# A two-layer graph network: gate products at steps 3, 5, 7 and 9, and probability copies ahead of the exps

### What is the reference?

```python
h = jnp.maximum(_layernorm(x), 0.0)
q, k, v = heads(h @ Wq + bq), heads(h @ Wk + bk), heads(h @ Wv + bv)
probs = softmax(q @ k.T / sqrt(64) + where(adj, 0, -9e15))
x = x + (probs @ v) @ Wf + bf                       # layer 0
f = jnp.maximum(_layernorm(x), 0.0)
h = f @ W                                           # 12 heads of 32
attn = leaky(tanh(h) @ w_src + (tanh(h) @ w_dst).T)
o = elu(softmax(where(adj, attn, -999)) @ h + b)
gate = sigmoid(f @ H_w.T + H_b)
x = x + gate * o + (1 - gate) * f                   # layer 1
```

### Which lines change?

The gate products go from steps 2, 3, 4, 5 to steps 3, 5, 7, 9, and VectorE's addition of the bias behind the factors of its step. The products still read `hT` at step 9, so the context chunks `cT` get another place, the space of `qT` and `kT`. ScalarE copies the transposed probabilities to `probsT` ahead of the exps of the same step. At step 4 the transpose of the maxima stands ahead of the scores, and `top` right behind them. The PSUM banks of layer 1 follow the new order.

```diff
-H_STEPS, GATE_STEPS = ((0, 0, 1, 1), (2, 3, 4, 5))
+H_STEPS, GATE_STEPS = ((0, 0, 1, 1), (3, 5, 7, 9))
...
-        layer1 += [("dT", 0)] * (s == TOP_STEP)
+        layer1 += [("dT", 0), ("top", 0)] * (s == TOP_STEP)
         layer1 += [("h", t) for t in at(H_STEPS, s)] + [("gate", t) for t in at(GATE_STEPS, s)]
-        layer1 += [("top", 0)] * (s == TOP_STEP)
-    layer1 += [("sT", 0)]
+        layer1 += [("sT", 0)] * (s == S_STEP)
...
+    shared = nc.sbuf_base
     qT, kT, v_sb = sb("qT", [P, KC, W]), sb("kT", [P, KC, W]), sb("v_sb", [P, T, H])
+    cT_hi = nc.alloc_sbuf_tensor_at("cT_hi", [P, KC, W], F32R, offset=shared)
+    cT_lo = nc.alloc_sbuf_tensor_at("cT_lo", [P, KC, W], F32R, offset=shared + KC * W * 4)
...
-    cT_hi, cT_lo = hT_hi, hT_lo
...
         for s in range(STEPS):
-            if p0 is not None and s % 2 == 0 and s // 2 < HEADS2:
-                scores(s // 2)
             if p1 is not None and s == TOP_STEP:
...
                 nc.tensor.transpose(bank_of("dT", 0)[:, 0:P], dmax2[:, :], ident[:, :]).then_inc(use1.sem, 1)
+            if p0 is not None and s % 2 == 0 and s // 2 < HEADS2:
+                scores(s // 2)
+            if p1 is not None and s == TOP_STEP:
...
+                nc.tensor.matmul(bank_of("top", 0)[:, 0:2 * AH], ones[:, :], top_diag[:, :],
+                                 start=True, stop=True).then_inc(use1.sem, 1)
```

On VectorE, the reduction to `top_c` and `top_diag` moves ahead of `nmax` in step 4, and the gate's addition from behind the normalising of `probs` to behind the factors `G`. On ScalarE the loop below moves, unchanged, from behind the copies of `h` to ahead of the exps:

```diff
+            for n in (s - 2, s - 1) if p0 is not None and s % 2 == 0 and 0 < s // 2 <= HEADS2 else ():
+                act.wait_ge(use0.sem, use0.upto(p0, filled("PT", n)))
...
+                nc.scalar.activation(probsT[:, n % 4, :, :].rearrange("p k q -> p (k q)"), o[:, :], ACT.Copy).then_inc(pt_done.sem, 1)
             if p0 is not None and s % 2 == 0 and s < UNITS:
                 for n in (s, s + 1):
```

More of the change, by code:

```diff
@@ L353, in project_T, with project @@
         return chunk_product(o[:, :], c, w_hi[name][:, c, seg(k)], w_lo[name][:, c, seg(k)], hT_hi[:, c, :], hT_lo[:, c, :])
-    def project(o, name, t, c):
-        return chunk_product(o[:, 0:H], c, hT_hi[:, c, seg(t)], hT_lo[:, c, seg(t)], w_hi[name][:, c, :], w_lo[name][:, c, :])
+    def project(o, name, t, c, hi=hT_hi, lo=hT_lo):
+        return chunk_product(o[:, 0:H], c, hi[:, c, seg(t)], lo[:, c, seg(t)], w_hi[name][:, c, :], w_lo[name][:, c, :])
     def tensor_body(pe, p0, p1, p2):
@@ L511, in tensor_body @@
                 nc.tensor.transpose(bank_of("dT", 0)[:, 0:P], dmax2[:, :], ident[:, :]).then_inc(use1.sem, 1)
+            if p0 is not None and s % 2 == 0 and s // 2 < HEADS2:
+                scores(s // 2)
+            if p1 is not None and s == TOP_STEP:
+                if used_before(p1, "top", 0):
+                    pe.wait_ge(*reader_done(p1, "top", 0))
+                pe.wait_ge(diag_done.sem, diag_done.upto(p1, 1))
+                nc.tensor.matmul(bank_of("top", 0)[:, 0:2 * AH], ones[:, :], top_diag[:, :],
+                                 start=True, stop=True).then_inc(use1.sem, 1)
             for what, name, t in [("h", "W1", t) for t in at(H_STEPS, s)] + [("gate", "Hw", t) for t in at(GATE_STEPS, s)]:
@@ L521, in tensor_body @@
                     last.then_inc(use1.sem, 1)
[L522 to L527, removed]
             if p0 is not None and s % 2 == 0 and 0 < s // 2 <= HEADS2:
@@ L549, in output @@
             for c in chunks:
-                last = project(bank_of("D", t), "Wf", t, c)
+                last = project(bank_of("D", t), "Wf", t, c, cT_hi, cT_lo)
             return last
@@ L719, in vector_body @@
                 acc_leave(q, p1)
+            if p1 is not None and s == TOP_STEP:
+                dve.wait_ge(use1.sem, use1.upto(p1, filled("dT", 0)))
+                chain_d1.link(dve, nc.vector.tensor_reduce(top_c[:, :], bank_of("dT", 0)[:, 0:P], AX.X, ALU.max), p1)
+                nc.vector.tensor_scalar(top_diag[:, :], ident[:, 0:2 * AH], top_c[:, 0:1], None,
+                                        ALU.mult).then_inc(diag_done.sem, 1)
             if p0 is not None and s % 2 == 0 and s < UNITS:
@@ L736, in vector_body @@
                                             ALU.mult).then_inc(pn1_done.sem, 1)
[L737 to L745, removed]
             for t in at(SD_STEPS, s) if p1 is not None else ():
@@ L781, in vector_body @@
                 nc.vector.tensor_copy(G[:, t % 2, 1, :, OD:E1], e_leak[:, t, :].unsqueeze(2)).then_inc(g1_done.sem, 1)
+            for t in at(GATE_STEPS, s) if p1 is not None else ():
+                dve.wait_ge(use1.sem, use1.upto(p1, filled("gate", t)))
+                o = bank_of("gate", t)
+                nc.vector.tensor_tensor(gl[:, t, :], o[:, 0:H], Hb_b[:, :], ALU.add).then_inc(gl_done.sem, 1)
             if p1 is not None and 0 <= s - FIRST < EARLY:
@@ L886, in scalar_body @@
                                          scale=rinv[:, n % 4, 0:1]).then_inc(pn0_done.sem, 1)
+            for n in (s - 2, s - 1) if p0 is not None and s % 2 == 0 and 0 < s // 2 <= HEADS2 else ():
+                act.wait_ge(use0.sem, use0.upto(p0, filled("PT", n)))
+                o = bank_of("PT", n)
+                if n >= 4:
+                    act.wait_ge(pv_done.sem, pv_done.upto(p0, n // 2 - 1))
+                elif due(p0 - 1, HEADS2):
+                    act.wait_ge(pv_done.sem, pv_done.upto(p0 - 1, HEADS2 - 1 + n // 2))
+                nc.scalar.activation(probsT[:, n % 4, :, :].rearrange("p k q -> p (k q)"), o[:, :], ACT.Copy).then_inc(pt_done.sem, 1)
             if p0 is not None and s % 2 == 0 and s < UNITS:
@@ L909, in scalar_body @@
                 nc.scalar.activation(h1[:, t, :, :].rearrange(flat), o[:, 0:H], ACT.Copy).then_inc(h1_done.sem, 1)
[L910 to L917, removed]
             if p1 is not None and s == PREPARE + 1:
```

### What did one profiled run look like?

How to read it: one execution, slowest core, us unless ns; L and a number is a source line. 1 busy time by engine, 2 the same in 40 slices (tenths; PEclk the granted TensorE clock), 3 DMA queues, 4 the chain that set the end, 5 groups by cost and what they waited for, 6 DMA issues and landing times.

```text
span 1645.6 us, 34964 instructions
## 1 busy us (share of the span) xinstructions
PE 1377.1 (84%) x11872; PEld 1104.0 (67%) x11920; DVE 1233.9 (75%) x3048; ACT 908.0 (55%) x2183; POOL 726.2 (44%) x799
## 2 busy tenths in 40 slices
PE   5688988979898897979979797997979889797654
PEld 4375866758577675857768585775858677585553
DVE  3237877878688787778878777887877788677877
ACT  4457374664737566373755637465573746547241
POOL 4024543635344363444536344453534445344454
PEclk9799998999899998999999899999989999799877
DMA  5000000101001010100101000010100001000000
GB/s 154 1 26 2 23 23 2 46 1 34 11 2 43 0 45 0 32 13 0 45 0 45 0 22 22 0 45 0 45 0 22 22 0 45 0 23 0 1 20 20
DMA packets 37645, 34.28 MB, mean 21 GB/s; under 512 B 18400, under 2 KB 37600, under 8 KB 37600
## 3 DMA queue, kind: packets, MB, share of 16 engines
q1 hardware_dynamic: 37600, 33.71, 6.8%
HBM read 21.12 MB, written 12.58 MB: 20 GB/s over the span
## 4 chain that ended last, share of the span: by engine, by line
issue 31%; PE 24%; POOL 18%; DVE 13%; ACT 12%; DMA 1%; POOLq 0%; SPq 0%; ACTq 0%; DVEq 0%
ACT probs L896 5%; PE bank L347 4%; PE bank L420 4%; PE bank L349 3%; PE bank L348 3%; PE bank L451 3%; DVE Mp L603 3%; POOL part L964 3%; ACT probsT L917 3%; POOL xb L999 3%; POOL hy L1019 3%; POOL h L970 2%; POOL h L993 2%; DVE nmax L724 1%; PE bank L434 1%
## 5 line engine op out<-in xcount | busy, mean ns | idle before, releaser
L603 DVE SCALAR_TENSOR_TENSOR Mp<-bank,d_neg,adj_n 128x256 bf16<-128x256 f32 x768 | 317.8, 476 | 64.8 <-PE bank L367 63.4
L896 ACT ACTIVATE probs<-bank,nmax 128x256 f32<-128x256 f32 x384 | 176.4, 473 | 167.7 <-DVE nmax L724 167.7
L1032 POOL TENSOR_TENSOR X<-G,X 128x792 bf16<-128x792 f32 x64 | 109.5, 1711 | 281.1 <-ACT X L926 280.9
L451 PE MATMUL bank<-probsT,v_sb 128*64 128x256 f32 x768 | 130.2, 469 | 114.1 <-ACT probsT L917 114.1
L724 DVE TENSOR_REDUCE nmax<-bank 128x2 f32<-128x512 f32 x192 | 123.3, 684 | 101.8 <-PE bank L420 101.7
L398 PE MATMUL bank<-X,Mp 128*128 128x66 bf16 x4608 | 189.7, 202 | 4.4 <-DVE Mp L603 4.4
L398 PEld LDWEIGHTS bank<-X,Mp 128*128 128x128 bf16 x4608 | 181.7, 103 | 12.2 <-DVE Mp L603 4.7
L451 PEld LDWEIGHTS bank<-probsT,v_sb 128*64 128x64 f32 x768 | 55.8, 160 | 152.5 <-ACT probsT L917 86.6
L964 POOL TENSOR_TENSOR part<-part 128x198 f32<-128x198 f32 x128 | 75.5, 612 | 168.0 <-DVE part L624 168.0
L367 PE MATMUL bank<-sT,sel 128*128 128x256 bf16 x384 | 80.9, 295 | 63.0 <-DVE Mp L603 56.6
L420 PE MATMUL bank<-kT,qT 64*128 64x256 f32 x768 | 121.7, 440 | 0.0
(11 more groups left out here) (149 smaller groups left out, 3975.4 us busy)
## 6 DMA issues: line engine op xcount, KB each, us to landing
x_sb<-in_x SPq DMA_DIRECT2D x16, 768.0 KB, 4.7
out<-hy SPq DMA_DIRECT2D x32, 384.0 KB, 2.4
adj_u<-in_adj SPq DMA_DIRECT2D x16, 128.0 KB, 4.5
adjT_u<-in_adjT SPq DMA_DIRECT2D x16, 128.0 KB, 2.4
y<-in_Wq SPq DMA_DIRECT2D x1, 576.0 KB, 5.9
hr<-in_Wk SPq DMA_DIRECT2D x1, 576.0 KB, 10.2
hy<-in_Wv SPq DMA_DIRECT2D x1, 576.0 KB, 9.9
gl<-in_Wf SPq DMA_DIRECT2D x1, 576.0 KB, 10.8
```

The costliest lines, as they stand in the source:

```text
L451: last = nc.tensor.matmul(ctx[side * HD:(side + 1) * HD, g * NODES:(g + 1) * NODES], v_sb[:, 2 * g + k, head * HD:(head + 1) * HD], probsT ...
L603: last = nc.vector.scalar_tensor_tensor(Mp[:, n % 2, k, j, :], o[:, k * NODES:(k + 1) * NODES], d_neg[:, t, head + k:head + k + 1], adj_n[ ...
L896: nc.scalar.activation(probs[:, n % 4, q, :], o[:, q * NODES:(q + 1) * NODES], ACT.Exp, bias=nmax[:, n % 4, q:q + 1], accum_out=rsum[:, n ...
L1032: nc.gpsimd.tensor_tensor(X[:, t, 2, :, :, :].rearrange(f3), G[:, t % 2, :, :, :].rearrange(f3), X[:, t, 1, :, :, :].rearrange(f3), ALU.su ...
```

### How fast was the old version?

| | |
|---|---|
| median of 3 runs | 1645.91 us (1641.17 to 1647.62) |
| the profiled execution: time, span | 1647.56 us, 1645.6 us |
| PE, DVE busy | 1377.1 us (84%), 1233.9 us (75%) |
| ACT, POOL busy | 908.0 us (55%), 726.2 us (44%) |
| granted TensorE clock, mean | 0.932 |
| one body, from the exps at 705.25 us to those at 799.72 us | 94.5 us |
| of the window from 724 to 737 us (13 us): PE, DVE, ACT busy | 7.26, 9.27, 11.21 us |

### Faster or slower?

Slower: a run takes 2.8% more time than it did.

The changed kernel took 1689.66 us (median of 4 runs, 1688.71 to 1690.12) against 1643.54 us (median of 4) for the kernel before: ratio 1.028, 95% interval 1.025 to 1.0311. It is slower by 46 us. In the profiled execution the span is 1686.8 us.

A forecast was written before the change was run, and what follows sets the result against it. It took ScalarE to become the loop in place of TensorE's wait, with VectorE nearly full behind its first `Mp`. Some 15 pairs at 0.65 us saved 10 us, giving 1636 us, between 1614 and 1656.

The forecast's parts named there:

- TensorE's wait before the context product goes almost entirely: Steps 4 to 9: context starts about 1.1 us after the transposes instead of 2.8; gate products fill part of the rest.
- ScalarE becomes the loop, its exps late at step 4 and even with before at step 10: Exps, behind copies and transposes, about 1 us later at step 2, nearly 2 at step 4, level with before at step 10.
- Nearly 2 us late at step 4: Step 4: exps begin nearly 2 us later than before, as the maximum transpose now stands ahead of the scores.
- The first neighbours 0.6 us earlier: VectorE's first `Mp` begins about 0.6 us earlier than 738.44; most of this reaches the end of the pair.
- 15 x 0.65 = 10 us: Whole kernel: some 15 pairs, each gaining 0.65 us, save 10 us in total.
- The way to the other side: Delay of steps 2 and 4 not made up by step 10: first `Mp` 0.7 us later, about 1656 us; slower given 0.23.

### Why was the prediction wrong?

**The main cause.** ScalarE's copies of the transposed probabilities, put ahead of the exps (ScalarE's exponentials for the softmax), made the kernel slower. With only that order put back the changed kernel took 1623.0 us instead of 1689.7; with only that order put into the kernel before, this took 1685.8 us instead of 1645.5. Per body, one turn of the pipeline, the order costs 5.16 us (100.70 to 95.54), through two waits:

- By step 4, 3.2 us (exps at 18.72 us after the body's first, 15.53 with the copies behind), 0.9 us of it by step 2. The exps now stand behind the copies and these behind TensorE's transposes. At step 4 TensorE, which now transposes layer 1's maxima ahead of the scores, first waits 2.78 us for VectorE to make them. The scores and transposes behind them run at a lower clock, ScalarE waits 2.50 us for the first transposes, and the exps begin at 727.67 us, 1.3 us behind VectorE's last maximum of their scores (726.42). With the copies behind the exps, TensorE's wait for the maxima is gone in all bodies but the last. With only the transpose of the maxima put back behind the scores the kernel took 1663.5 us.
- From step 4 to step 10, 1.8 us (22.8 against 21.0 us). ScalarE's second conversion of a tile's factors (into `X`) now follows the exps directly, so GpSimd's subtraction of that tile starts about 1 us earlier against VectorE's work. It falls on VectorE's 12-element copy for the next tile's factors (`G`), which takes 1.67 us instead of 0.17 at steps 7 and 9. ScalarE waits 1.5 us for it in each turn of two steps.

Holding GpSimd's subtraction back until VectorE's small copies are made, with the transpose of the maxima also behind the scores again, brought 1585.7 us with the copies still ahead. That the overlap costs time is shown by this; what the hold is worth with the maxima's transpose left ahead was not run, so the split of the loss rests on the timelines. How much of those 1585.7 us the order itself gives or takes is open too, since the hold was not run with the copies behind.

**Point by point.**

- *TensorE's wait before the context product goes almost entirely.* Half right: the page's idle time ahead of these products fell from 114.1 to 57.2 us. The waits for the maxima, 44.3 us, took most of what was won. And the context product was to begin about 1.1 us behind the transposes; at step 9 it began 3.6 us behind them (739.46 to 743.07), because ScalarE, held by the small copy, came to the copies only at 741.87.
- *ScalarE becomes the loop, its exps late at step 4 and even with before at step 10.* That it becomes the loop is right. The failed step is "even with before at step 10": the exps were 4.3 us late at step 4 and still 4.1 us late at step 10, where the loop was to have made the delay up. The term that was wrong is the turn of the loop, two steps: it took 7.6 us, because the small copy in it took 1.67 us. The prediction does not print its price of a turn; at the 0.17 us that the kernel before shows for the copy at steps 7 and 9 there is time to catch up. With the overlap gone (and the maxima's transpose put back) the turn took 6.1 us, and exps that were 1.2 us late at step 4 were 1.3 us early at step 10. The kernel before itself shows the overlap, at step 11, where the same copy takes 1.68 us. The prediction has no term for it at the steps whose order on ScalarE the change moves.
- *Nearly 2 us late at step 4.* The mechanism was right and the size wrong: 4.3 us in the mean. The prediction has no term for the clock: behind the wait the scores took 2.03 us instead of 1.13 and the transposes 1.59 instead of 1.09, together 1.4 us. With that transpose put back, the exps were 1.2 us late.
- *The first neighbours 0.6 us earlier, and 15 x 0.65 = 10 us.* They came 4.5 us later (39.14 against 34.63 us after the body's first exp, in the mean).
- *The way to the other side,* the rival that the prediction named, that the delay of steps 2 and 4 is not made up by step 10, is what happened, at 3.5 us a body instead of the 0.7 that I gave it.
- The body that I compared with, 94.5 us, was one of the short ones: the 13 before average 97.20 us. Bodies with the same work took 94.5 us at a granted clock of 0.98 and 100.0 us at 0.91.

The rest of the change was worth having: spread gates and step 4 as changed, with the copies behind the exps, took 1623.0 us, 0.9893 times before (0.9859 to 0.9927).

### What carries over to other kernels?

Moving one operation in an engine's order moves every later one against the other engines: look for the operations that this brings to run at the same time, above all on VectorE and GpSimd, and price them by a row where they already overlap, not by one where they don't. An operation put ahead inherits all waits of its input: ask what stands in front of that input's producer. A busy time of ten times the usual, ending with another engine's operation, is a wait that no idle column shows.

### What did the runs show of the hardware?

A VectorE operation of 12 elements per partition took 1.67 us instead of 0.17 whenever it began during GpSimd's subtraction, as a copy and as a maximum of an operand in SBUF with itself alike, and ended within 0.05 us of it: 46 of the 64 copies of the changed kernel, 16 of those before, none with the subtraction held. The first copy of each body took 0.80 us and ended in the same way with a product of GpSimd. The subtraction too was longer, up to 2.07 us against 1.69, where it began during VectorE's product into `G` (738.00 us, where the product runs 0.55 us from 737.94). The Trainium skill, "SBUF — State Buffer", section "Who interferes with whom", states that the two engines share a port pair under an exclusive lock, and that copies in a two-port mode as well as operations with two SBUF inputs contend for it with GpSimd. The trace agrees, with 1.67 us for both forms; in which mode the copy ran no run shows.

TensorE's granted clock fell behind some short idle times and not behind others. Busy time by stretch (us; PE, PEld, DVE, ACT, POOL with counts, then the granted clock), step 4 of one body after and of one before:

```profile
722.40:727.20 4.80, 4.79 (x23) 3.56 (x24) 3.61 (x14) 1.03 (x3) 0.00 (x0) 0.64 0.00 0
```

```profile
717.00:724.00 7.00, 6.73 (x46) 5.22 (x45) 5.39 (x21) 4.89 (x18) 0.38 (x1) 1.00 0.00 0
```

Behind the idle 2.78 us the stretch after shows 0.64, a mix of the two levels (1.2 and 2.4 GHz); the stretch before, without such a wait, stayed at 1.00, the 2.4 GHz level. But a wait of this length does not settle it. In the kernel before, from the second body on, 24 context products came behind a wait of 2.72 to 2.80 us; 14 of them took 1.08 or 1.09 us and 10 took 1.97 or 1.98. One of each, from the PE timeline:

```profile
630.54 1.98 PE L451 MATMUL bank<-probsT,v_sb 128*64 128x256 f32 x8 [2.79 <-ACT probsT L917]
...
730.49 1.08 PE L451 MATMUL bank<-probsT,v_sb 128*64 128x256 f32 x8 [2.79 <-ACT probsT L917]
```

What decides between the two these runs do not show.

One part of the kernel did gain from the copies ahead: the first body, where layer 1 has no work yet, took 64.94 us instead of 76.87. It took 76.61 us with the copies behind the exps again, and 64.76 in the kernel before with only the copies ahead.
